# Two residual graph layers on one core: steps of eight graphs in place of four

## The diff under test

Eight graphs make an octet of 1024 columns, and every step works on one octet: 80 steps in place of 160. Each of the four PSUM tensors holds two banks: ps_rz takes first r and then z of a step, ps_n first the state's and then the messages' part of n, ps_agg the edge sums, ps_l all parts of layer 0 and the turns of x1 and h, one after the other. An octet has one buffer x1 from the load of x over the layernorms to the store (10 such buffers are kept). The state's halves are turned by DMA in all five layers. bn_stats runs over two graphs interleaved, with no bn_aggr; the small sums (variance, mean, shift, degree) run on POOL. n_gate has one buffer in place of two. The order on the engines is written anew and unrolled.

```diff
-QUADS = 4
-BATCH = 4
+OCTETS = 4
+BATCH = 8
...
-        names = ("ps_t", "ps_agg", "ps_r", "ps_z", "ps_in", "ps_hn", "ps_a", "ps_b")
+        ps_rz, ps_n, ps_agg, ps_l = (
+            ctx.enter_context(nc.psum_tensor(name, [P, COLS], F32)) for name in ("ps_rz", "ps_n", "ps_agg", "ps_l"))
...
TensorE, a slot:
+                    wait(pe, z_done, n)
+                    product(ps_rz, w_state[0], state, True, False)
+                    wait(pe, agg_hi_done, n + 1)
+                    wait(pe, agg_lo_done, n + 1)
+                    product(ps_rz, w_msgs[0], msgs, False, True).then_inc(r_mm, 1)
+                    wait(pe, cand_done, n)
+                    product(ps_n, w_state[2], state, True, True).then_inc(hn_mm, 1)
...
+                    pe.wait_ge(nat_in[s % 2], 16 * (s // 2 + 1))
+                    wait(pe, adj01_done, octet_of(s) + 1)
+                    wait(pe, agg_lo_done, s)
+                    for b in range(BATCH):
...
+                if is_step(n):
+                    wait(pe, r_done, n + 1)
+                    product(ps_rz, w_state[1], state, True, False)
+                    product(ps_rz, w_msgs[1], msgs, False, True).then_inc(z_mm, 1)
+                    wait(pe, rh_done, n + 1)
+                    product(ps_n, w_msgs[2], msgs, True, True).then_inc(in_mm, 1)
+                other_parts(n)
VectorE, a slot (the parts of layer 0 left out but for the statistics):
+                    wait(dve, half_hi_done, s + 1)
+                    nc.vector.scalar_tensor_tensor(half[:, s % OCTETS, 1, :], h_of(s), MESSAGE_SCALE,
...
+                    nc.vector.scalar_tensor_tensor(cand[:], ps_n[:], bias_hn[:], r_gate[:], ALU.add, ALU.mult)\
+                        .then_inc(rh_done, 1)
...
+                    nc.vector.scalar_tensor_tensor(agg_lo[:, s % 2, :], ps_agg[:], SUM_SCALE / MESSAGE_SCALE,
...
+                s = n - 1
+                if is_step(s):
+                    wait(dve, zdiff_done, s + 1)
+                    nc.vector.tensor_tensor(h_of(s), n_gate[:], diff[:], ALU.add).then_inc(h_done, 1)
+
+                for o in in_slot(adjT_slot, n - 4):
+                    wait(dve, s0_done, o + 1)
+                    statistics(norms[0], norm_sems[0], o)
+                for o in in_slot(hT_slot, n - 2):
+                    wait(dve, w_done, o + 1)
+                    statistics(norms[1], norm_sems[1], o)
+
+                if is_step(n):
+                    wait(dve, rh_done, n + 1)
+                    wait(dve, in_mm, n + 1)
+                    nc.vector.tensor_tensor(cand[:], ps_n[:], cand[:], ALU.add).then_inc(cand_done, 1)
POOL, the sums of a layernorm:
+                nc.gpsimd.tensor_tensor(norm["var"][:, i, :], norm["stats"][:, i, :, 2], one_pth[:], ALU.mult)\
...
+                nc.gpsimd.tensor_tensor(norm["minus_mean"][:, i, :], norm["stats"][:, i, :, 1], minus_one[:], ALU.mult)\
...
+                nc.gpsimd.tensor_tensor(norm["ve"][:, i, :], norm["var"][:, i, :], eps_tile[:], ALU.add)\
...
+                nc.gpsimd.tensor_tensor(norm["rstd"][:, i, :], norm["ve"][:, i, :], minus_half[:], ALU.pow)\
...
+                nc.gpsimd.tensor_tensor(norm["shift"][:, i, :], norm["minus_mean"][:, i, :], norm["rstd"][:, i, :],
```

More of the change, by code:

```diff
@@ L48, in resnorm_graph_kernel @@
     GATES = w_ih.shape[0] // FEATS
[L49 to L53, removed]
+    assert NODES == P and FEATS == P and GRAPHS == P and GATES == 3 and LAYERS == 5
+    NO = GRAPHS // BATCH
+    ROUND = LAYERS * OCTETS
+    STEPS = NO * LAYERS
     x_v = x.rearrange("(m b) n f -> m n b f", b=BATCH)
@@ L58, in resnorm_graph_kernel, with adjT_slot, x1T_slot, hT_slot @@
     out_v = out.rearrange("(m b) n f -> m n b f", b=BATCH)
+    def adjT_slot(o):
+        return ROUND * (o // OCTETS - 1) + 4 + 3 * (o % OCTETS) if o >= OCTETS else o - 10
+    def x1T_slot(o):
+        return ROUND * (o // OCTETS) + o % OCTETS - 4
+    def hT_slot(o):
+        return ROUND * (o // OCTETS + 1) + o % OCTETS
+    def conv_slot(o):
+        return adjT_slot(o) + 1
+    def lin_slot(o):
+        return adjT_slot(o) + 2
+    FIRST_SLOT = adjT_slot(0) - 1
+    LAST_SLOT = hT_slot(NO - 1) + 5
+    TURN_SLOT, MESSAGE_SLOT = FIRST_SLOT + 3, FIRST_SLOT + 4
+    RAW, KEPT, TINY = 3, 10, 4
+    def in_slot(slot_of, n):
+        return [o for o in range(NO) if slot_of(o) == n]
+    def is_step(n):
+        return 0 <= n < STEPS
+    def octet_of(n):
+        return OCTETS * (n // ROUND) + n % OCTETS
+    def layer_of(n):
+        return n % ROUND // OCTETS
+    def last_step(o):
+        return ROUND * (o // OCTETS) + ROUND - OCTETS + o % OCTETS
     with ExitStack() as ctx:
@@ L84, in resnorm_graph_kernel @@
         msg_lo = sb("msg_lo", [P, LAYERS, GATES * P], F16)
+        bias_rz = sb("bias_rz", [P, 2])
+        eps_tile = sb("eps_tile", [P, BATCH])
+        minus_half = sb("minus_half", [P, BATCH])
+        minus_one = sb("minus_one", [P, BATCH])
+        one = sb("one", [P, BATCH])
+        one_pth = sb("one_pth", [P, BATCH])
         weight_top = sb("weight_top", [P, 1])
@@ L99, in resnorm_graph_kernel @@
         w_hh_scaled = sb("w_hh_scaled", [P, GATES, P])
[L100 to L111, removed]
-        convT = sb("convT", [P, COLS])
[L113 to L125, removed]
+        x1 = sb("x1", [P, KEPT, COLS])
+        adj_raw = sb("adj_raw", [P, RAW, COLS])
+        adj01 = sb("adj01", [P, 2, OCTETS, COLS], F16)
+        deg_sum = sb("deg_sum", [P, TINY, BATCH])
+        deg_scaled = sb("deg_scaled", [P, TINY, BATCH])
+        deg = sb("deg", [P, TINY, BATCH])
+        d_inv = sb("d_inv", [P, TINY, BATCH])
+        xd = sb("xd", [P, COLS])
+        normT = sb("normT", [P, COLS])
+        convT = sb("convT", [P, COLS])
+        norms = []
+        for i in range(2):
+            norms.append({name: sb(f"{name}{i}", [P, TINY, BATCH])
+                          for name in ("var", "ve", "rstd", "minus_mean", "shift")})
+            norms[i]["stats"] = sb(f"stats{i}", [P, TINY, BATCH, 3])
+        h = sb("h", [P, 2, OCTETS, COLS])
+        half = sb("half", [P, OCTETS, 2, COLS], F16)
         nat = sb("nat", [P, 2, 2, COLS], F16)
@@ L179, in resnorm_graph_kernel @@
         msg_lo_set = sem("msg_lo_set")
-        adj_in = [sem(f"adj_in{q}") for q in range(QUADS)]
-        x_in = [sem(f"x_in{q}") for q in range(QUADS)]
+        adj_in = [sem(f"adj_in{i}") for i in range(RAW)]
+        x_in = [sem(f"x_in{i}") for i in range(KEPT)]
         deg_sum_done = sem("deg_sum_done")
+        deg_scaled_done = sem("deg_scaled_done")
         deg_done = sem("deg_done")
+        d_inv_done = sem("d_inv_done")
         adj01_done = sem("adj01_done")
-        d_inv_done = sem("d_inv_done")
         xd_done = sem("xd_done")
@@ L194, in resnorm_graph_kernel @@
         s0_done = sem("s0_done")
[L195 to L198, removed]
         x1_done = sem("x1_done")
+        x1T_mm = sem("x1T_mm")
+        h0_done = sem("h0_done")
+        norm_sems = [{name: sem(f"{name}{i}_done") for name in ("stats", "var", "ve", "rstd", "minus_mean", "shift")}
+                     for i in range(2)]
         half_hi_done = sem("half_hi_done")
         half_lo_done = sem("half_lo_done")
-        turn_asked = sem("turn_asked")
         nat_in = [sem(f"nat_in{i}") for i in range(2)]
@@ L242, in wait @@
         def wait(engine, semaphore, count):
-            if not isinstance(count, int) or count > 0:
+            if count > 0:
                 engine.wait_ge(semaphore, count)
[L247 to L275, removed]
@@ L295, in first_group, with wait_adj, wait_x, h_of @@
[L295 to L299, removed]
+        def wait_adj(engine, o):
+            engine.wait_ge(adj_in[o % RAW], 16 * (o // RAW + 1))
+        def wait_x(engine, o):
+            engine.wait_ge(x_in[o % KEPT], 16 * (o // KEPT + 1))
+        def h_of(n):
+            return h[:, n // ROUND % 2, n % OCTETS, :]
+        def h_of_octet(o):
+            return h[:, o // OCTETS % 2, o % OCTETS, :]
@@ L301, in _, with x1_of @@
+        def x1_of(o):
+            return x1[:, o % KEPT, :]
+        SLOTS = range(FIRST_SLOT - 3, LAST_SLOT + 1)
+        MSG_BANKS = ((ps_rz, 0), (ps_rz, 4), (ps_n, 0), (ps_n, 4), (ps_agg, 4))
+        USES = [(part, o) for n in SLOTS
+                for part, slot_of in (("hT", hT_slot), ("x1T", x1T_slot), ("lin", lin_slot), ("conv", conv_slot),
+                                      ("adjT", adjT_slot))
+                for o in in_slot(slot_of, n)]
         @block.sync
         def _(sp):
[L303 to L309, removed]
@@ L313, in group @@
[L313 to L335, removed]
@@ L337, in _, with load_adj @@
[L337 to L347, removed]
+            def load_adj(o):
+                wait(sp, deg_sum_done, o - RAW + 1)
+                wait(sp, adj01_done, o - RAW + 1)
+                wait(sp, adjT_mm, o - RAW + 1)
+                sp.dma_start(by_graph(adj_raw[:, o % RAW, :]), adj_v[o]).then_inc(adj_in[o % RAW], 16)
@@ L349, in _ @@
+            for i in range(KEPT):
```

(224 more changed lines are left out.)

537 lines of the change are left out of this document (104 added, 433 removed).

## The program it belongs to

```python
# layer 0: normalised adjacency, linear, relu; then residual and layernorm
A = adj * alpha + eye;  d = A.sum(2) ** -0.5
y = relu((d[:, :, None] * A * d[:, None, :]) @ x @ W.T + b)
x1 = layernorm(x + y)
# layer 1: five rounds of message passing with a GRU cell
A = (adj != 0);  h = x1
for l in range(5):
    m = h @ weight[l]
    agg = einsum('bij,bid->bjd', A, m)
    gi, gh = agg @ w_ih.T + b_ih, h @ w_hh.T + b_hh      # split into r, z, n
    r, z = sigmoid(i_r + h_r), sigmoid(i_z + h_z)
    n = tanh(i_n + r * h_n)
    h = (1 - z) * n + z * h
out = layernorm(x1 + h * mask)
```

## Baseline

| | before |
|---|---|
| median of 3 runs | 962.76 us |
| profiled execution, time / span | 963.42 / 961.6 us |
| TensorE matmul busy | 838.4 us (87%) |
| VectorE busy | 838.1 us (87%) |
| ScalarE busy | 667.2 us (69%) |
| POOL (GpSimd) busy | 603.1 us (63%) |
| mean granted TensorE clock | 0.988 |

### Profiler output for the unedited kernel

One profiled execution on the slowest core, in us unless ns is written; L12 is line 12 of the kernel. 1 busy time (PEld: TensorE's weight loads), 2 busy tenths in 40 slices (PEclk: granted clock), 3 DMA queues, 4 the chain that ended last, 5 costly groups with the idle time before them and its releaser, 6 DMA issues.

```text
span 961.6 us, 17747 instructions
## 1 busy us (share of the span) xinstructions
PE 838.4 (87%) x5081; PEld 451.4 (47%) x5081; DVE 838.1 (87%) x1851; ACT 667.2 (69%) x1163; POOL 603.1 (63%) x523
## 2 busy tenths in 40 slices
PE   2699988898989999898988998889998999989993
PEld 2445444554454444454545454455445444544432
DVE  4888889999899998999889998799989999897776
ACT  0586667677786768677786777767768676876765
POOL 3346665677666777477756667467765677746655
PEclk9999999999999999999999999999999999999997
DMA  5313331134403343033321433113340223203331
GB/s 126 88 24 67 68 76 33 35 77 83 95 21 78 78 88 67 15 77 81 86 55 23 88 78 77 47 35 77 78 96 26 56 56 64 47 13 66 66 74 48
DMA packets 187777, 60.88 MB, mean 63 GB/s; under 512 B 136838, under 2 KB 187660, under 8 KB 187676
## 3 DMA queue, kind: packets, MB, share of 16 engines
q1 hardware_dynamic: 185856, 58.74, 28.0%
q10 hardware_dynamic: 1756, 0.86, 0.4%
q0 software_dynamic: 64, 0.07, 0.1%
HBM read 17.70 MB, written 8.39 MB: 27 GB/s over the span
## 4 chain that ended last, share of the span: by engine, by line
DVE 31%; PE 22%; issue 20%; ACT 18%; DMA 4%; DVEq 3%; POOL 2%; ACTq 0%; POOLq 0%; SPq 0%
DVE half L808 6%; DVE cand L836 6%; ACT r_gate L585 5%; DVE cand L825 5%; DVE agg_lo L830 4%; ACT half L569 3%; ACT z_gate L579 3%; DMA nat<-half 3%; ACT x L547 2%; DVEq L701 2%; ACT w L552 2%; PE ps_r L385 2%; PE ps_z L385 2%; PE ps_r L387 2%; PE ps_r L386 2%
## 5 line engine op out<-in xcount | busy, mean ns | idle before, releaser
L909 POOL TENSOR_TENSOR diff<-h,n_gate 128x512 f32<-128x512 f32 x160 | 207.7, 1298 | 263.2 <-ACT n_gate L619 263.2
L619 ACT ACTIVATE n_gate<-cand,miscT,unscale 128x512 f32<-128x512 f32 x160 | 130.1, 813 | 213.4 <-DVE cand L836 213.2
L914 POOL TENSOR_TENSOR diff<-diff,z_gate 128x512 f32<-128x512 f32 x160 | 236.8, 1480 | 47.2 <-ACT z_gate L579 38.6
L808 DVE SCALAR_TENSOR_TENSOR half<-h,half 128x512 f16<-128x512 f32 x160 | 150.8, 943 | 44.5 <-ACT half L569 44.0
L825 DVE SCALAR_TENSOR_TENSOR cand<-ps_hn,bias_hn,r_gate 128x512 f32<-128x512 f32 x160 | 118.7, 742 | 40.3 <-ACT r_gate L585 27.8
L585 ACT ACTIVATE r_gate<-ps_r,bias_rz,unscale 128x512 f32<-128x512 f32 x160 | 122.5, 766 | 6.7 <-PE ps_r L387 6.0
L579 ACT ACTIVATE z_gate<-ps_z,bias_rz,unscale 128x512 f32<-128x512 f32 x160 | 121.6, 760 | 1.8 <-issue 1.8
L836 DVE TENSOR_TENSOR cand<-ps_in,cand 128x512 f32<-128x512 f32 x160 | 108.8, 680 | 5.0 <-PE ps_in L387 4.8
L830 DVE SCALAR_TENSOR_TENSOR agg_lo<-ps_agg,agg_hi 128x512 f16<-128x512 f32 x160 | 108.7, 679 | 2.7 <-ACT agg_hi L591 2.0
L840 DVE TENSOR_TENSOR h<-n_gate,diff 128x512 f32<-128x512 f32 x160 | 108.9, 680 | 0.7 <-POOL diff L914 0.7
L591 ACT ACTIVATE agg_hi<-ps_agg 128x512 f16<-128x512 f32 x160 | 94.0, 587 | 9.9 <-PE ps_agg L433 9.9
(11 more groups left out here) (136 smaller groups left out, 1915.3 us busy)
## 6 DMA issues: line engine op xcount, KB each, us to landing
adj_raw<-in_adj_dram SPq DMA_DIRECT2D x32, 256.0 KB, 3.1
x_raw<-in_x_dram SPq DMA_DIRECT2D x32, 256.0 KB, 3.5
out_dram<-w SPq DMA_DIRECT2D x32, 256.0 KB, 2.4
nat<-half SPq DMA_TRANSPOSE x128, 3.0
weight_in<-in_L_gnn_weight_dram ACTq DMA_DIRECT2D x1, 320.0 KB, 9.7
w_ih_in<-in_L_gnn_w_ih_dram ACTq DMA_DIRECT2D x1, 192.0 KB, 8.5
w_hh_in<-in_L_gnn_w_hh_dram ACTq DMA_DIRECT2D x1, 192.0 KB, 11.5
w_in<-in_L_gnn_W_dram ACTq DMA_DIRECT2D x1, 64.0 KB
```

The lines of the kernel that those rows point to most:

```text
L619: nc.scalar.activation(n_gate[:, s % 2, :], cand[:], ACT.Tanh, bias=biasT[:, 2:3], scale=unscale[:, 2:3]).then_inc(n_done, 1)
L808: nc.vector.scalar_tensor_tensor(half[:, q2, 1, :], h[:, q2, :], MESSAGE_SCALE, half[:, q2, 0, :], ALU.mult, ALU.subtract)\
L909: nc.gpsimd.tensor_tensor(diff[:], h[:, (s - 1) % QUADS, :], n_gate[:, (s - 1) % 2, :], ALU.subtract).then_inc(diff_done, 1)
L914: nc.gpsimd.tensor_tensor(diff[:], diff[:], z_gate[:], ALU.mult).then_inc(zdiff_done, 1)
```

## Expected

The prediction took a chain over POOL, h, cand and tanh, about 10.3 us a step, to bound the changed kernel, above TensorE's floor. Start, steps and end summed as 60 + 80 x 10.3 + 40 = 924 us, range 872 to 975.

## Timing with the edit

Run time went down by 3.3%.

The changed kernel takes 929.56 us (median of 4 runs, 927.51 to 931.46) against 961.4 us; the ratio is 0.9666 with a 95% interval of 0.9633 to 0.97. It is 32 us faster.

A forecast was written before the change was run, and what follows sets the result against it.

The forecast's parts named there:

- Bounded by two engines: Kernel before: no single engine bounds it; VectorE and TensorE are each 87% busy.
- TensorE's floor: Steps: TensorE's own matmul issue, at most 10.0 us for eight graphs, none of it removed by the change.
- The floor's own terms: Per four-graph step: eighteen 512-column matmuls 0.22 us apart, eight small ones, five transpose groups per five steps; about 5.0 us.
- the eight small matmuls: TensorE's issue in a step of four graphs: the eight small matmuls take at most 0.66 us.
- The chain over POOL, h, cand and tanh: Each step: diff, its product, h, cand and tanh follow each other; mean about 10.3 us a step.
- The bare slot: Step without statistics: 2.6 + 2.6 + 1.2 + 1.2 + 1.2 us, with handovers 9.2 us.
- A slot with statistics: 8 steps of 20: statistics (about 1.6 us) between h and cand, POOL's five small sums behind; 11 to 12 us.
- the forecast's own slots: Steps in 20 slots, 8 with statistics at 11 to 12 us, bare chain 9.2 us; mean given as about 10.3.
- The start: Ahead of the steps: 11 slots of octets, about 60 us against 47.7.
- The end: After the last step: the last four octets are normalised there, about 40 us against 21.
- The other side: Steps: POOL slows by VectorE's traffic, chain sets 11.2 us in every slot, 985 us with longer ends; slower 0.19.

## Afterwards

### Why the prediction was right, and which of its sizes were wrong

The main cause: the kernel is 32 us faster because eight graphs' worth of steps take 9.80 us in place of 11.19, as VectorE was relieved and TensorE hardly waits any more (91% busy within the steps before, 98.7% after). Over the run that is 116 us; a start longer by 57 us and an end longer by 26 us take 83 of them away.

- **Which part earns it.** With statistics, aggregation, shift and degree put back on VectorE, the octets took 965.9 us, no gain over the 962.0 of the kernel before in the same series. With the same sums moved to POOL in the kernel of quads and nothing else changed, it took 910.8 us, as TensorE's wait for the low half of the edge sums fell from 39.6 us to 10.5. So the net gain comes from the small sums, and the octets on top of them cost 19 us. The wide steps shorten the steps too (889.8 to 800.7 us with the sums back), but their ends cost what they save. Within the steps the two do not add up: 89 us and 50 us alone, 116 together. With both, TensorE is 98.7% busy, so its issue leaves no room for more.
- **Bounded by two engines, TensorE the floor.** The forecast put TensorE's floor at 10.0 us at most and VectorE at 8.5 us. Measured: TensorE 98.7% busy in steps of 9.80 us, VectorE 611.4 of 773.5 us, 7.7 us a step. Right in kind; both bounds were a little high. The floor's own terms are off in two places that nearly cancel: the eight small matmuls were priced with the gap behind them, and convolution and linear layer, with eight f32 matmuls per quad, were priced like the turns, which have four.
- **The chain over POOL, h, cand and tanh.** It was forecast as the limit, at 10.3 us a step. This step failed: the chain is there, but it is shorter than was said, and TensorE is the limit. With a third of the matmuls of each product left out, a step takes 9.35 us and the chain shows as what ended last. The bare slot was put at 9.2 us; the last steps of the trace after, which carry nothing else, are 8.91 us from diff, POOL's first operation of a step, to the next diff, 0.29 of them a wait for TensorE:

```profile
874.30 2.35 POOL L731 TENSOR_TENSOR diff<-h,n_gate 128x1024 f32<-128x1024 f32 x1 [4.12 <-ACT n_gate L479]
...
883.21 2.36 POOL L731 TENSOR_TENSOR diff<-h,n_gate 128x1024 f32<-128x1024 f32 x1 [4.13 <-ACT n_gate L479]
```

Diff, which is h minus n, and its product with z take 2.41 and 2.36 us, not 2.6 each. A slot with statistics was put at 11 to 12 us and is 10.4 in the run with fewer matmuls. The mean of the forecast's own slots is 9.9 to 10.3 us, and its sum took the upper end. So TensorE came first, at 9.80, and 80 steps were over-priced by 80 x 0.5 = 40 us.
- **The start.** Forecast at about 60 us to the first r matmul, from eleven slots of an octet; it is 106.7. This step failed too. The slots left out that all parts of layer 0 take turns in one PSUM tensor, where they had four banks of their own before. With two more PSUM tensors for the first four octets alone, the first r_gate came 16.8 us earlier and the kernel took 912.4 us. The rest, some 40 us, is not explained by a run. With the two tensors, the trace has 26 of them between the first convolution and the first turn of a layernormed x1, and 15 between that turn and the first step. TensorE, waiting between the parts, was granted 0.50 of its clock from 60 to 80 us, the lower of its two levels (1.2 GHz); an octet's f32 convolution took 3.75 us there, against 1.95 in the steps, where the granted clock is 1.00 (2.4 GHz).
- **The end.** Forecast 40 us in place of 21; from the last step's first r matmul to the end it is 48, where it was 21. The transposes of the four last octets wait for each other through ps_l and VectorE; the last three start 4.3 us apart. The forecast added this end, which holds the last step, to 80 steps, though 80 starts have 79 intervals between them: one step of 10.3 us was counted twice.
- **The other side.** The way to a slower kernel was that POOL slows by VectorE's traffic and the chain sets 11.2 us in every slot. POOL did not slow down: the mean of the product on diff rose only from 1.48 to 2.36 us for twice the columns, so that side did not come about. (Its 985 us take 79 intervals; with the 80 of the forecast it would be 996.)

That the forecast of 924 us came within 6 us of 929.56 is luck: 40 us for too slow a step and 10 us for one step too many nearly cancelled a start that was 47 us too short and an end that was 8 us too short. It is the direction and the floor that were understood, not the sum.

### What to carry to other kernels

Widening the step of a software pipeline saves fixed costs in every step and pays for them at the fill and the drain, which grow with the step: here 89 us against 93. Look first for the small operations of the busiest engine, above all those that go to another engine and back, and move them as a whole; that alone gave 51 us here, and with the wider steps on top only 32 were left. And when PSUM tensors are merged to make room, check each stretch of the kernel, not only the steady one, for parts that now take turns.

### What the hardware showed that was not expected

VectorE operations with two SBUF inputs stood still while POOL worked on SBUF. In the kernel before, the shift of 128x4 takes 128 ns at least and 971 in the median, and s of 512 columns 679 at least and 1758 in the median (min/median/max):

```profile
L795 DVE SCALAR_TENSOR_TENSOR shift<-mv,rstd x32: 128/971/1233, 37.5 to 841.7; 128x4 f32<-128x4 f32 x32
```

```profile
L724 DVE SCALAR_TENSOR_TENSOR s<-y,x_raw x32: 679/1758/1770, 28.5 to 830.9; 128x512 f32<-128x512 f32 x32
```

The timeline shows one such case; the shift ends at 476.87, with POOL's operation at 476.85. Of these 32 shifts 21 took 0.97 us or more, and all 21 end 0.01 to 0.03 us behind an operation of POOL:

```profile
475.58 1.27 POOL L909 TENSOR_TENSOR diff<-h,n_gate 128x512 f32<-128x512 f32 x1
...
475.89 0.98 DVE L795 SCALAR_TENSOR_TENSOR shift<-mv,rstd 128x4 f32<-128x4 f32 x1
```

The Trainium skill, "SBUF — State Buffer", section "SBUF: two separate sides", says that VectorE and GpSimd share one port pair as an exclusive lock, and that a VectorE operation with two SBUF inputs waits for the whole of a GpSimd operation that reads SBUF and started first; this trace agrees. So part of what the shifts cost VectorE before was time behind POOL, however few their columns. With the sums on POOL, s, the sum of x and the linear layer's output, mostly fell out of step with POOL: its median is 684 ns in place of 1758, and all 32 took 23.0 us in place of 43.2. In the changed kernel, s reads one input from PSUM and takes 1.22 us for 1024 columns; the split of the state still reads two from SBUF and averages 1.30 us, against 0.94 us for half as many columns before.
